# One-hot counts of sorted edge tiles in bfloat16, as a matmul of their own

**Trace summary.** How to read it: one execution, slowest core, us unless ns; L and a number is a source line. 1 busy time by engine, 2 the same in 40 slices (tenths; PEclk the granted TensorE clock), 3 DMA queues, 4 the chain that set the end, 5 groups by cost and what they waited for, 6 DMA issues and landing times.

```text
span 588.0 us, 8587 instructions
## 1 busy us (share of the span) xinstructions
PE 573.8 (98%) x3027; PEld 487.2 (83%) x3027; DVE 462.1 (79%) x791; ACT 368.6 (63%) x564; POOL 224.9 (38%) x211
## 2 busy tenths in 40 slices
PE   7999999999999999999999999999999999999995
PEld 5788888888888888888888888888888889677763
DVE  5986597777878887788998789879766566898767
ACT  6876786677777766777776678767366444311342
POOL 4065677566666544545444555530000010200101
PEclk9999999999999999999999999999999999999998
DMA  8265487375577626556563875323172404000001
GB/s 287 90 206 205 157 267 234 96 269 173 177 218 199 211 94 227 159 158 209 166 203 115 309 244 183 104 82 91 46 289 106 150 2 144 0 2 0 1 0 36
DMA packets 34504, 86.86 MB, mean 148 GB/s; under 512 B 3872, under 2 KB 23200, under 8 KB 29856
## 3 DMA queue, kind: packets, MB, share of 16 engines
q1 hardware_dynamic: 27264, 67.09, 36.6%
q0 software_dynamic: 6912, 19.10, 8.6%
q10 hardware_dynamic: 288, 0.13, 0.1%
HBM read 66.69 MB, written 19.62 MB: 147 GB/s over the span
## 4 chain that ended last, share of the span: by engine, by line
PE 85%; DVE 8%; ACT 2%; issue 2%; POOL 1%; DMA 1%; POOLq 0%; ACTq 0%
PE ps L1381 28%; PE ps L1441 10%; PE ps L1599 7%; PE ps L1447 5%; PE ps L1423 5%; PE ps L1484 5%; PE ps L1419 5%; PE ps L1418 4%; PE ps L1561 4%; PE ps L1640 2%; PE ps L1486 2%; PE ps L1696 1%; PE ps L1611 1%; PE ps L1630 1%; DVE hi_pack L910 1%
## 5 line engine op out<-in xcount | busy, mean ns | idle before, releaser
L499 POOL DMA_INDIRECT sorted_rows<-m,place x120 | 167.1, 1392 | 150.8 <-ACT m L562 122.7
L545 ACT ACTIVATE m_hi<-ps,cols 128x512 fp32r<-128x512 f32 x128 | 88.6, 692 | 65.7 <-PE ps L1381 40.5
L879 DVE TENSOR_TENSOR m_lo<-m_out,m_hi 128x512 fp32r<-128x512 f32 x128 | 88.6, 693 | 49.6 <-ACT m_out L547 46.7
L1381 PE MATMUL ps<-x_hi,w_hi 128*128 128x512 f32 x244 | 95.5, 391 | 0.0
L1381 PE MATMUL ps<-x_lo,w_hi 128*128 128x512 f32 x244 | 95.5, 391 | 0.0
L1381 PE MATMUL ps<-x_hi,w_lo 128*128 128x512 f32 x244 | 95.2, 390 | 0.0
L547 ACT ACTIVATE m_out<-ps,cols 128x512 f32<-128x512 f32 x128 | 88.4, 690 | 0.0
L753 DVE TENSOR_TENSOR x_lo<-x_raw,x_hi 128x1024 fp32r<-128x1024 f32 x62 | 73.1, 1219 | 5.3 <-ACT x_hi L539 5.3
L1441 PE MATMUL ps<-w_lo,m_hi 128*128 128x256 f32 x256 | 64.2, 283 | 0.0
L1441 PE MATMUL ps<-w_hi,m_hi 128*128 128x256 f32 x256 | 64.0, 283 | 0.0
L562 ACT ACTIVATE m<-m_in 128x512 f32<-128x512 f32 x64 | 39.5, 634 | 38.9 <-DVE m_in L892 38.9
(11 more groups left out here) (239 smaller groups left out, 1140.8 us busy)
## 6 DMA issues: line engine op xcount, KB each, us to landing
x_raw<-in_edges_dram SPq DMA_DIRECT2D x31, 1024.0 KB, 6.2
sorted_raw<-sorted_rows SPq DMA_DIRECT2D x24, 647.5 KB, 4.4
sorted_raw<-sorted_rows SPq DMA_DIRECT2D x6, 518.0 KB, 4.1
d_w<-in_d_dram SPq DMA_DIRECT2D x3, 1024.0 KB, 4.7
d_w<-in_d_dram SPq DMA_DIRECT2D x1, 3072.0 KB, 9.8
rows<-in_rows_dram SPq DMA_DIRECT2D x1, 2176.0 KB, 8.3
sorted_rows<-m,place POOLq DMA_INDIRECT x120, 4.4
w_raw<-in_w_dram SPq DMA_DIRECT2D x4, 256.0 KB, 6.0
```

The source lines that it names most:

```text
L499: pool.indirect_dma_start(out=sorted_d, out_offset=bass.IndirectOffsetOnAxis(ap=place[:, at:at + 1], axis=0), in_=m2[:, b % 2, t], in_offs ...
L545: nc.scalar.activation(out_hi[:, m], ps[:, bank], ACT.Gelu, bias=col(bias, m)).then_inc(hi_signal, 1)
L879: nc.vector.tensor_tensor(lo[:, m], m_out[:, m], hi[:, m].bitcast(F32), ALU.subtract).then_inc(done, 1)
L1381: last = nc.tensor.matmul(out, left, right, start=(k == 0 and i == 0), stop=(k == KE - 1 and i == 2))
```

**Old kernel.**

- time, three runs: 589.23, 589.62, 590.24 us; median 589.62
- the profiled execution: its span, from the first to the last instruction, is 588.0 us; its own time, a little more, isn't listed apart from the three above
- TensorE busy: 573.8 us (98%)
- TensorE weight loads busy: 487.2 us (83%)
- VectorE busy: 462.1 us (79%)
- ScalarE busy: 368.6 us (63%)
- GpSimd busy: 224.9 us (38%)
- granted TensorE clock, mean: 0.997 of full

**Computes.**

```python
m = gelu(h_E @ m0_w + m0_b)               # h_E: 16384 x 512, m: 16384 x 256
m = gelu(m @ m1_w + m1_b)
m = gelu(m @ m2_w + m2_b)
dh = segment_sum(m, src_idx, 512) / 30.0
h = layer_norm(h_V + dh); h = layer_norm(h + mlp(h))   # x = layer_norm(x + h)
# second layer, on nodes, with the same edges
msg = x1[dst] * x1[src]
attn_out = segment_sum(msg, dst, 512)     # the kernel uses a 512 x 512 table of edge counts
...
```

**Modification.** The tile that held the rounded rows and the packed one-hots side by side, `hi_pack`, becomes two tiles. The packed one-hots are bfloat16 now. ScalarE makes a bfloat16 copy of `src_hot` for each chunk, with two new semaphores, and TensorE does three matmuls of 256 columns for a tile in place of one of 512 and one of 256.

```diff
-        hi_pack = sb("hi_pack", [P, 2, CHUNK, H + 2 * P], F32R)
+        sorted_hi = sb("sorted_hi", [P, 2, CHUNK, H], F32R)
+        pack_hot = sb("pack_hot", [P, 2, CHUNK, 2 * P], BF16)
         sorted_lo = sb("sorted_lo", [P, 2, CHUNK, H], F32R)
         src_hot = sb("src_hot", [P, 2, CHUNK, P], F32R)
+        src_hot_half = sb("src_hot_half", [P, 2, CHUNK, P], BF16)
...
-        sorted_hi, pack_hot = hi_pack[:, :, :, 0:H], hi_pack[:, :, :, H:]
...
+            def halve_src(q):
+
+                _, _, n = CHUNKS[q]
+                act.wait_ge(src_hot_done, q + 1)
+                nc.scalar.activation(src_hot_half[:, q % 2, 0:n], src_hot[:, q % 2, 0:n], ACT.Copy).then_inc(src_half_done, 1)
...
                 gelu_2(b, 0)
                 gelu_2(b, 1)
+                if b >= LAG_PREP:
+                    halve_src(b - LAG_PREP)
                 gelu_0(b + 1, 1)
...
             round_sorted(NQ - 4)
+            halve_src(NQ - 4)
             gelu_1(NBLK - 1, 0)
             gelu_1(NBLK - 1, 1)
             for q in range(NQ - 3, NQ):
                 round_sorted(q)
+                halve_src(q)
...
-                nc.vector.tensor_tensor(src_hot[:, q % 2, 0:n], every, local, ALU.is_equal)
+                nc.vector.tensor_tensor(src_hot[:, q % 2, 0:n], every, local, ALU.is_equal).then_inc(src_hot_done, 1)
...
                     hot = src_hot[:, q % 2, t]
-                    nc.tensor.matmul(group_both[:, g], hot, hi_pack[:, q % 2, t], start=False, stop=False,
+                    if t == 0:
+                        pe.wait_ge(src_half_done, q + 1)
+                    nc.tensor.matmul(group_cnt[:, g], src_hot_half[:, q % 2, t], pack_hot[:, q % 2, t], start=False, stop=False,
+                                     skip_group_check=True)
+                    nc.tensor.matmul(group_sum[:, g], hot, sorted_hi[:, q % 2, t], start=False, stop=False,
                                      skip_group_check=True)
                     last = nc.tensor.matmul(group_sum[:, g], hot, sorted_lo[:, q % 2, t], start=False, stop=True,
                                             skip_group_check=True)
```

More of the change, by code:

```diff
@@ L334, in gnn_kernel @@
         sorted_hi_done, sorted_ready, sorted_summed = sem("sorted_hi_done"), sem("sorted_ready"), sem("sorted_summed")
+        src_hot_done, src_half_done = sem("src_hot_done"), sem("src_half_done")
         direct_split, direct_hot_done, direct_summed = sem("direct_split"), sem("direct_hot_done"), sem("direct_summed")
```

**Outcome.** Change in run time: +0.21%.

| | before | changed |
|---|---|---|
| median | 589.74 us (12 runs, 589.23 to 590.65) | 591.13 us (12 runs, 590.32 to 591.71) |
| ratio | | 1.0021, 95% interval 1.0014 to 1.0029 |
| profiled execution | span 588.0 us | span 589.7 us, its own time 591.51 us |
| TensorE busy / products | 573.8 us / 3027 | 575.7 us / 3171 |
| weight loads busy | 487.2 us | 485.5 us |

A forecast was written before the change was run, and what follows sets the result against it. The prediction took TensorE to bound the kernel while edge tiles are summed: 589.6 us, plus 0.6 for tiles, plus 0.1 for ScalarE, less 0.4 for a wait, gave 589.9 us, range 588.2 to 592.2.

The forecast's parts named there:

- TensorE sets the pace: While edge tiles are summed, about 93 to 423 us, TensorE bounds the time; it waited only once, 0.4 us.
- The tile's price: Sorted tile on TensorE: 0.35 us becomes three 0.12 us products, 0.36 us; 5 to 10 ns for 144 tiles, +0.6 us.
- The strongest way to the other side: Sorted tiles: 16-bit product at 0.107 us saves 10 ns a tile, ending about 587.9 us; faster by over 0.2%: 0.16.
- The opposite risk: Second register-computed address per tile could stall TensorE's queue between short products, costing some microseconds; no chance of its own given.
- free in the blocks and 0.1 us at the end: ScalarE's 128x640 copy, about 0.7 us, fits a 1.04 us idle gap in most blocks; 0.1 us allowed in the last.
- may get much shorter: VectorE's packed one-hots, 16-bit on both sides, may fall well below 0.41 us; time freed off the path except at the end.
- The wait of 0.4 us at the end: TensorE's wait on the last VectorE subtraction, held up by the last one-hots and direct blocks' split, can go: -0.4 us.
- The sum: Whole kernel: 589.6 + 0.6 (tiles) + 0.1 (ScalarE) - 0.4 (wait) = 589.9 us.
- The likeliest case: Whole kernel's time stays within 0.2% of before, chance 0.54; slower by over 0.2% had 0.30, faster 0.16.

The follow-up runs named there:

- the cut alone: Kernel before with only each sorted tile's 512-column product cut into two of 256, all float32r, no copy; 590.18 us, ratio 1.0003.
- the copy alone: Kernel before plus only a ScalarE in-place float32r copy of each chunk's source one-hots and TensorE's wait for it; 590.42 us, ratio 1.0010.

**Why the prediction was right on the whole, and where its steps were off.**

The main cause: TensorE, which is never idle in these blocks, pays about 0.02 us each time that a bfloat16 product is set between float32r products. The changed kernel does that once for every tile, 144 times, and this eats more than the shorter bfloat16 products save. The measure is the distance from the second to the 25th burst, a burst being the products of one chunk's tiles in a row: 23 blocks with 109 tiles, 293.63 us before and 294.70 us after the change. With all count products of a chunk put ahead of the others, and nothing else altered, it was 293.02 us, and the kernel took 589.50 us, below the 590.11 us of the kernel before beside it. In float32r alone, with the wide product cut in two, it was 293.93 us in either order. With the bfloat16 products of neighbouring tiles set together, 69 stretches of them and not 109, it was 293.85 us, and the kernel took 590.42 us, beside 590.35 for the kernel before.

The account over 23 blocks and 109 tiles, in differences of measured kernels:

| | us |
|---|---|
| cutting the 512-column product in two, in float32r: 293.93 - 293.63 | +0.30 |
| 109 count products in bfloat16 and not float32r, with one stretch a chunk: 293.02 - 293.93 | -0.91 |
| 109 stretches of bfloat16 and not 23: 294.70 - 293.02 | +1.68 |
| the change: 294.70 - 293.63 | +1.07 |

Taking 0.0195 us for each of the 23 stretches out of the second line, a bfloat16 product is (0.91 + 0.45) / 109 = 12 ns shorter than a float32r one of 256 columns, 0.107 us for 0.120.

Point by point:

- That TensorE sets the pace and that only the price of a tile on it matters: right. It waited 0.2 us in the changed kernel.
- The tile's price, forecast as 5 to 10 ns more and entered as 0.6 us in all: this is the step that failed, by its size and by its reason. It measured 9.8 ns a tile, 1.07 us for the 109 tiles of the 23 blocks alone. The price of the last 30 tiles did not reach the time, since TensorE waited less behind them. The forecast took a bfloat16 product between float32r ones to cost what a float32r product of 256 columns costs, 0.12 us, and the excess to come from the additional product. The additional product was worth 2.8 ns a tile (5 ns while the sorted tiles are summed, about half of it given back in layer 1 right behind); the rest is what the changes of type cost over what the narrower type saves. That a tile took 0.36 us, like three products of 0.12 us, is a near-cancellation, and so luck.
- The strongest way to the other side, bfloat16 products at 0.107 us: true of the product itself, and yet the time did not follow, since the interleaving ate more than the product gave. Only the kernel with all count products of a chunk put first ends on that side.
- The opposite risk, a second register-computed address for each tile: it was there, as an instruction of 51 ns on TensorE's queue for each tile beside the one of 55 ns that the kernel before had too. With the cut alone the kernel had both addresses as well and lost only 0.30 us in the 23 blocks, cut included, so no cost of some microseconds came of it.
- ScalarE, forecast at 0.7 us for a copy, free in the blocks and 0.1 us at the end: the copy took 0.72 us and was free in the blocks (293.60 us with the copy alone, 293.63 without). At the end it cost more than forecast where it stood alone, a new 0.4 us wait and a last reload 0.8 us later. In the changed kernel the last reload was 0.4 us later (16.4 us behind the 25th burst for 16.0) and the new wait did not come.
- VectorE: "may get much shorter" missed. The packed one-hots went from 407 to 340 ns, so with 16-bit types on both sides they became a sixth shorter. The page "VectorE: DVE Perf Modes" of the Trainium skill, section "The perf-mode tier table", gives this operation four times the speed for 2048 elements of bfloat16, 693 ns, and twice for float32, 1227 ns. These 256 elements, with two scalars of each row, went only 1.2 times as fast as before, and for this kernel the measurement decides; which of the differences does it was not tried. Five of them stand 0.26 us apart for 0.32. At the end that probably made up for most of the copy: the last subtraction on VectorE, counted from the start of the 25th burst, ended at 22.38 us before, at 23.18 with the copy alone and at 22.46 in the changed kernel.
- The wait of 0.4 us at the end, forecast to go: it fell to 0.2 us, but not because VectorE was earlier, which is the reason that was given. VectorE ended 0.08 us later, counted as above, and TensorE came 0.25 us later, about what 30 tiles at 9.8 ns make. With the same narrower one-hots and the same copy, but the counts grouped by chunk or in pairs, the wait was 0.4 us as before. So this term of the sum gained nothing.
- The sum: 589.9 us was forecast, 0.3 us above before, with a range of 588.2 to 592.2; 591.13 us was measured, inside it. The likeliest case, no change beyond 0.2%, was narrowly missed at 0.21%; the direction of the sum was right. Against the forecast, 109 tiles alone cost 1.07 us where 0.6 was entered for all 144, and the end, which was to give 0.4 us less 0.1, gave nothing.

**What to carry to other kernels.**

A narrower type for one of several interleaved products has to be priced in its order: here a bfloat16 product was 12 ns shorter, but every stretch of them among float32r products cost about 20 ns, so it lost one by one and gained when the products of a chunk were grouped. Where an engine is busy without a gap, small terms are measured best in the trace, over many equal blocks between two marks: over the 23 blocks two pairs of kernels that should agree did so to 0.03 and to 0.01 us, where the medians of whole runs are sure to some 0.5 us only. A cut of a product is not free either (13.5 ns each in layer 0), and work moved to an idle gap of another engine can be free in the middle and still cost at the end.

**What the runs showed of the hardware.**

- Float32r products of 256 columns stand 0.120 us apart, bfloat16 ones 0.11 us; a stretch of bfloat16 products between float32r ones costs about 0.02 us beside that (0.018 to 0.021 us by 23, 69 and 109 stretches).
- Weight loads of 128 columns take 96 ns in bfloat16 and 188 ns in float32r. The bfloat16 load starts with its own product, not one product ahead; the row of the float32r product behind it is 363 ns long and starts 0.04 us behind the bfloat16 one. TensorE was full all the same, so such rows can't be read as distances; even the length of a burst can't, as the cut alone shows, and the distance over whole blocks is what counts.
- A 512-column float32r product took 0.234 us among the sorted tiles and 0.228 us in layer 0. Among the sorted tiles the two halves took 0.239 us.
- A ScalarE copy of 128x640 takes 0.72 us whether it writes bfloat16 (722 ns) or float32r (723 ns).
